# Moving the transposes of the new rows and the store of base and new rows in the first layer of a two-layer graph kernel

## The chip, the cores and the metric

The kernel runs on one core of one Trainium2 chip. The metric is the device time of one execution in microseconds; of several runs the median is taken.

## What is computed

Two message-passing layers run over 50000 nodes of 160 features (64 scalars, 32 vectors of 3) and 50000 edges sorted by their target. Around each stands a layer norm with ReLU and a residual. The first layer, cut to what matters:

```python
h = jnp.maximum(_layernorm(x, axis=-1), 0.0)
xs, xv = s @ W1_s / 8, einsum(v, W1_v) / sqrt(32)          # of h
w = silu(edge_embed @ fc_w1 + fc_b1) @ fc_w2 + fc_b2       # radial weights of an edge
msg = concat([w_ss * xs[src] * sh0, w_vv * dot(xv[src], sh1), w_sv * xs[src] * sh1, w_vs * xv[src] * sh0])
agg = segment_sum(msg, dst) / sqrt(E / 2 / N)
out = agg @ W2 + h @ Wsc
x = x + h + gated(out)                                     # silu of scalars, silu gates on vectors
```

The second layer takes `h = relu(layernorm(x))` of these new rows, two products of it with weights of its own (one to be gathered along edges, one that stays with the node, both called "pre" below), messages, sums, and adds to `x`.

## The kernel before

Each layer takes 205 turns. The nodes lie in ten lanes of 5000; a turn takes two neighbouring lanes, and in each of them 128 edges and the 128 nodes in which they may end. How far a lane got is computed on the chip while it runs (a "lane plan", every third turn of the first 123). All engines run a software pipeline that is written out by hand: `step(T)` of an engine is called once a turn, and `T(k)` is the turn that began k steps ago. So an engine's order within a step is the order of the lines in its `step`, and semaphores hold the engines together.

In the first layer a turn t passes through these steps on TensorE (lines of the kernel before): `transposes` of the gathered and of the own rows (L1559, L1562) at T(1); at T(2) `radial` (L1573) and `edges`, the products of the edges' rows and the radial weights (L1589, L1592, L1596); at T(4) `sums`, the one-hot sums of the messages (L1613); at T(5) `outputs` (L1628, L1635); at T(7) `transposes2` (L1645), which transposes the normalised new rows; at T(8) `pre` (L1657), their products for the second layer. The steps of different turns follow one another on the engine.

ScalarE copies and activates what TensorE made: `copy_hT` (L1419) after `transposes`, `hidden_act` (L1401) after `radial`, `copy_xw` (L1428, then L1435) after `edges`, `copy_agg` (L1455) after `sums`, `gates` (L1464) after `outputs`, `copy_hT2` (L1481) after `transposes2`, `scale_pre` (L1489) after `pre`. `node_h` (L1410) and `node_h2` (L1472) normalise own and new rows. In some turns early in the layer it also converts features of the second layer (L545). It issues one transfer in each turn, the store of base and new rows into `base_tab` (L1517).

VectorE makes statistics, messages and the one-hot (L1195), multiplies by the gates (L1247), and in `residual` (L1154) fills the row buffer `kept`, which has eight slots; it therefore waits until the stores of eight turns before have landed. GpSimd gathers rows (L1066) and takes roots. SyncE is a queue of loads and stores: in a step it loads edges and features (L935, L939) and own rows (L1007) for the turn three ahead, then `store_rows` stores the two new tables of rows (L969), after `scale_pre` of that turn, and then, early in the layer, copies of features (L929, L524). Every third turn it stores the lane plan (L589), for which it waits for VectorE.

`hT2_ps`, the target of `transposes2`, are columns 768 to 1151 of the tile `front_ps`, which is four pieces of 512 columns. It shares the second piece with the target of `transposes` and the third with that of `edges`. So before, TensorE put `transposes2` between `edges` and `transposes`, and `copy_xw` was held until it was done:

```python
                    if not t.serial:
                        hold(act, hT2_done, t.n - 4)
                    act.copy(xw_sb[:, t.half, 0:b, 0:D + W_SS], w_ps[:, 0:b, 0:D + W_SS]).then_inc(xw_copied, 1)
```

In the next step `radial` waits for the second half of that copy (`scaled_ready`), since it writes the same piece.

Of the kernel before, what the change touches and what calls it, by code (L numbers as in the profile page):

```python
# [36 lines left out]
D = MUL0 + VEC  # L37
# [8 lines left out]
PAIR = 2  # L46
PER = LANES // PAIR
NB = STEPS * PER
# [18 lines left out]
KEPT = 3 * D  # L67
# [3 lines left out]
PRE = 8  # L71
# [53 lines left out]
def hold(eng, sem, count):  # L125

    if isinstance(count, int) and count <= 0:
        return
    eng.wait_ge(sem, count)
# [632 lines left out]
def one_layer(nc, ctx, layer, node_rows, edge_rows, new_dram, v):  # L762
    first = layer == 0
# [155 lines left out]
    with nc.Block() as block:  # L919
        @block.sync  # L920
        def _(sp):
# [37 lines left out]
            def store_rows(t):  # L959
                after_neighbour(sp, t)  # L960
                if first and t.n == 0:
                    sp.wait_ge(v["s_pads"], 16)
                if first:
                    sp.wait_ge(ev_ready, t.m * PAIR + PAIR)
                else:
                    sp.wait_ge(rows_ready, t.m + 1)
                for j in range(PAIR):
                    row = stored_node(t, j) + (t.lane + j) * P
                    sp.dma_start(new_dram[bass.ds(row, P), :], kept[:, t.slot, j, 0:D]).then_inc(stored[t.slot], 16)  # L969

            def fetch_second(n):

# [422 lines left out]
        def _(act):  # L1395
# [25 lines left out]
            def copy_xw(t):  # L1421
                b = t.tiles
                act.wait_ge(xw_done, t.n + 1)
                hold(act, msg_ready, t.freed(2))
                if first:
                    if not t.serial:
                        hold(act, hT2_done, t.n - 4)
                    act.copy(xw_sb[:, t.half, 0:b, 0:D + W_SS], w_ps[:, 0:b, 0:D + W_SS]).then_inc(xw_copied, 1)  # L1428
                    act.wait_ge(she_ready, t.n + 1)
                else:  # L1430
                    act.copy(xw_sb[:, t.half, 0:b, D:D + W_SS], w_ps[:, 0:b, 0:W_SS]).then_inc(xw_copied, 1)
                    if t.serial:
                        act.wait_ge(win_in[t.slot], window_loads(t))
                for j in range(b):
                    ins = act.activation(xw_sb[:, t.half, j, D + W_SS:D + WN], w_ps[:, j, xw - SW:xw] if first else w_ps[:, j, W_SS:WN],  # L1435
                                         ACT.Copy, scale=harmonics(t)[:, j, 0:1])
                ins.then_inc(scaled_ready, 1)
# [38 lines left out]
            def copy_hT2(t):  # L1476
                b = t.tiles
                act.wait_ge(hT2_done, t.m + 1)
                wait_hT(act, hT_done, t, PRE - 2)
                hold(act, pre_done, t.freed_m(1))  # L1480
                act.copy(hT2[:, :], hT2_ps).then_inc(hT2_copied, 1)  # L1481

# [9 lines left out]
            def step(T):  # L1492
                if (t := T(0)) and first:
                    second_features.scalar(act, t.n)
                if (t := T(PRE)) and first:
                    copy_hT2(t)
                if (t := T(2)) and first:
                    copy_hT(t)
                if (t := T(3)) and not first:
                    spread(t, 0)  # L1500
                if t := T(4):
                    copy_agg(t)
                if (t := T(2)) and first:
                    hidden_act(t)
                if (t := T(3)) and not first:
                    spread(t, 1)
                if (t := T(7)) and first:
                    node_h2(t)
                if (t := T(1)) and first:
                    node_h(t)  # L1510
                if (t := T(PRE)) and first:
                    scale_pre(t)
                if t := T(5):
                    gates(t)
                if (t := T(PRE)) and first:
                    act.wait_ge(ev_ready, t.m * PAIR + PAIR)
                    act.dma_start(base_tab[t.n], kept[:, t.slot, :, D:KEPT]).then_inc(stored[t.slot], 16)  # L1517
                if t := T(2):
                    copy_xw(t)
                if (t := T(1)) and not first:  # L1520
                    hidden_act(t)
# [23 lines left out]
        def _(pe):  # L1545
# [8 lines left out]

            def transposes(t):
                hold(pe, hT_copied, t.freed(1))
                pe.wait_ge(he_ready, t.n + 1)
                for c in range(PARTS_X):
                    pe.transpose(front[:, c * P:(c + 1) * P], pair_cols(he[:, t.half, c, :, :]), ident[:, :])  # L1559
# [79 lines left out]
            def transposes2(t):  # L1639
                pe.wait_ge(h2_ready, t.m + 1)  # L1640
                hold(pe, hT2_copied, t.freed_m(1))
                wait_hT(pe, hT_copied, t, PRE - 3)
                pe.wait_ge(scaled_ready, t.n + 1 if t.serial else min(t.n + 5, NB))
                for c in range(PARTS_X):
                    ins = pe.transpose(hT2_ps[:, c * NT:(c + 1) * NT], pair_cols(h2[:, c, :, :]), ident[0:NT, 0:NT])  # L1645
                ins.then_inc(hT2_done, 1)
# [15 lines left out]

            def step(T):
                if t := T(4):
                    sums(t, [0] if first else [0, 1])
                if (t := T(2)) and first:
                    radial(t)
                if (t := T(4)) and first:
                    sums(t, [1])
                if t := T(5):  # L1670
                    outputs(t)
                if (t := T(PRE)) and first:
                    pre(t)
                if t := T(2):
                    edges(t)
                if (t := T(7)) and first:
                    transposes2(t)
                if t := T(1):
                    if first:
                        transposes(t)  # L1680
# [116 lines left out]
```

## Time and profile before

| | us |
|---|---|
| median of 3 runs | 2292.04 |
| lowest and highest | 2290.28, 2293.85 |
| the profiled execution | 2290.28 |
| its span, first to last instruction | 2288.5 |
| first layer, quiet part | about 900 to 1440 of the span |
| second layer | from about 1550 |

The profiled execution is the fastest of the three runs. Times in rows are microseconds from the start of its span. PE is TensorE's matmuls and PEld its weight loads, DVE is VectorE, ACT ScalarE, POOL GpSimd; SPq is SyncE's queue and ACTq ScalarE's, where an entry is the issue of a transfer and not the transfer. An fp32 matmul stands in the profile as two loads and two matmuls.

### The profile page before, as it was taken

The numbers are of one execution on the slowest core, as the hardware profiler recorded it, in microseconds if no ns is written. First come the engines' busy times: TensorE is split into PE (matmuls) and PEld (weight loads), VectorE is DVE, ScalarE is ACT, GpSimd is POOL, SyncE is SP. The second block draws the span as 40 slices with busy tenths as digits, with TensorE's granted clock in tenths as the row PEclk, the third lists the DMA queues.
The fourth block names the chain that finished last, engine by engine and source line by source line (L and its number), as shares of the span: only waits on it lengthen the run. The fifth ranks groups of instructions, "written<-read, shape, count | busy, mean of one in ns | idle before, by whom it ended". The sixth has DMA issues, their size and how long they took to land. (4 is left out here: it accounts for less than half of the span.)

```text
span 2288.5 us, 79209 instructions
## 1 busy us (share of the span) xinstructions
PE 2145.7 (94%) x22003; PEld 2027.5 (89%) x22004; DVE 1910.0 (83%) x8636; ACT 1919.0 (84%) x5167; POOL 1570.8 (69%) x1925
## 2 busy tenths in 40 slices
PE   0899999999999999999999999949999999999997
PEld 0788988889998999899999999839999999999996
DVE  5888998889998989989898998717888888888885
ACT  2687888779898989889999999828999999999995
POOL 4876888778888888777777777416555555555551
PEclk9999999999999999999999999959999999999998
DMA  5465557745555555444444454318778777787783
GB/s 162 87 158 146 145 136 196 191 122 137 137 128 125 138 124 139 120 131 134 130 133 134 129 135 129 97 55 223 204 197 207 202 206 199 201 207 199 197 203 95
DMA packets 498819, 351.30 MB, mean 154 GB/s; under 512 B 188108, under 2 KB 484030, under 8 KB 498382
## 3 DMA queue, kind: packets, MB, share of 16 engines
q1 hardware_dynamic: 401007, 209.61, 35.9%
q0 software_dynamic: 41472, 69.42, 14.3%
q10 hardware_dynamic: 55904, 67.22, 8.4%
q8 instruction: 182, 2.98, 0.5%
q14 instruction: 254, 2.08, 0.3%
HBM read 199.00 MB, written 151.77 MB: 153 GB/s over the span
## 5 line engine op out<-in xcount | busy, mean ns | idle before, releaser
L1066 POOL DMA_INDIRECT xg<-table,from_row x411 | 415.5, 1011 | 329.6 <-DVE msg L1239 216.5
L1628 PE MATMUL out_ps<-w_out,aggT 128*128 128x128 f32 (+1 forms) x4932 | 602.1, 272 | 27.8 <-issue 14.3
L1628 PEld LDWEIGHTS out_ps<-w_out,aggT 128*128 128x128 f32 x4932 | 587.0, 193 | 35.0 <-issue 21.6
L1066 POOL DMA_INDIRECT xg<-in_x,win x411 | 474.4, 1154 | 141.1 <-issue 118.5
L1613 PE MATMUL agg_ps<-sel,msg 128*128 128x128 f32 x3708 | 521.5, 283 | 12.3 <-DVE msg L1239 8.3
L1613 PEld LDWEIGHTS agg_ps<-sel,msg 128*128 128x128 f32 x3708 | 460.8, 194 | 15.3 <-DVE msg L1239 13.7
L1444 ACT ACTIVATE msg<-pw,win 128x64 f32<-128x64 f32 x1233 | 345.7, 364 | 5.1 <-DVE pw L1220 5.1
L1455 ACT COPY aggT<-agg_ps 128x768 f32<-128x768 f32 (+1 forms) x310 | 248.1, 800 | 40.3 <-PE agg_ps L1613 15.1
L1079 POOL TENSOR_TENSOR rs<-ve,neghalf 128x4 f32<-128x4 f32 x206 | 252.1, 1224 | 17.2
L1410 ACT ACTIVATE hn<-xn,nmr,rs 128x192 f32<-128x192 f32 x411 | 201.2, 540 | 48.8 <-DVE nmr L1171 48.8
L1489 ACT ACTIVATE kept<-out_ps,a_sb 128x320 f32<-128x320 f32 x410 | 193.7, 524 | 44.2 <-PE out_ps L1657 33.2
L1428 ACT COPY xw_sb<-front_ps 128x512 f32<-128x512 f32 x206 | 120.5, 585 | 107.4 <-PE front_ps L1645 100.6
L1472 ACT ACTIVATE h<-kept,nmr,rs 128x192 f32<-128x192 f32 x411 | 201.8, 546 | 3.6 <-DVE nmr L1287 3.6
L1088 POOL TENSOR_SCALAR ve<-mv 128x2 f32<-128x2 f32 x206 | 75.5, 367 | 174.5 <-DVE mv L1280 162.2
L1657 PE MATMUL out_ps<-w_pre,hT 64*128 64x128 f32 (+1 forms) x2466 | 184.6, 283 | 4.9 <-ACT hT L1481 4.9
L1598 PE MATMUL front_ps<-w_fc,hid 100*128 100x192 f32 x822 | 181.0, 344 | 1.9 <-ACT hid L1403 1.9
L1090 POOL TENSOR_TENSOR rs<-ve,neghalf 128x2 f32<-128x2 f32 x206 | 168.8, 820 | 17.2
L1635 PE MATMUL out_ps<-w_sc,hT 64*128 64x96 f32 (+2 forms) x2466 | 179.7, 279 | 0.0
L1589 PE MATMUL front_ps<-w_lin,hT 64*128 64x64 f32 (+1 forms) x2466 | 172.3, 273 | 6.0 <-ACT hid L1401 2.4
L1419 ACT ACTIVATE hT<-front_ps 128x768 f32<-128x768 f32 x206 | 173.0, 840 | 2.6 <-PE front_ps L1562 2.5
L1195 DVE TENSOR_TENSOR sel<-iota_n,rel 128x256 f32<-128x256 f32 x410 | 171.6, 419 | 0.0
L1635 PEld LDWEIGHTS out_ps<-w_sc,hT 64*128 64x128 f32 x2466 | 156.7, 190 | 13.9
(194 smaller groups left out, 4906.2 us busy)
## 6 DMA issues: line engine op xcount, KB each, us to landing
base_tab<-kept ACTq DMA_DIRECT2D x205, 320.0 KB
kept<-base_tab SPq DMA_DIRECT2D x205, 320.0 KB
xn<-in_x SPq DMA_DIRECT2D x411, 80.5 KB, 2.0
table<-kept SPq DMA_DIRECT2D x410, 80.0 KB
out<-kept SPq DMA_DIRECT2D x410, 80.0 KB
ee_sb<-ee_parts SPq DMA_DIRECT2D x411, 22.5 KB, 1.7
ee_parts<-part SPq DMA_DIRECT2D x45, 196.0 KB
ee_sb<-ee_parts SPq DMA_DIRECT2D x411, 18.0 KB
```

The source lines that it names most:

```text
L1066: pool.indirect_dma_start(out=xg[:, t.slot, j, 0:D], out_offset=None, in_=edge_rows, in_offset=bass.IndirectOffsetOnAxis(ap=at, axis=0)).t ...
L1079: pool.tensor_tensor(rs[:, t.half, :, 0:b], ve[:, :, 0:b], neghalf[:, 0:2 * b].rearrange("p (a b) -> p a b", a=2), ALU.pow).then_inc(rs_re ...
L1410: ins = act.activation(hn[0:NT, t.half, :, j, :], in_parts(xn[0:NT, t.slot, j, :]), ACT.Relu, bias=nmr[0:NT, t.half, j:j + 1], scale=rs[0: ...
L1444: ins = act.activation(msg[:, t.half, j, 1 + c, 0:MUL0], pw[:, j, :], ACT.Copy, scale=harmonics(t)[:, j, 1 + c:2 + c])
L1455: act.copy(aggT[:, t.half, 0:b, :, :], sums_ps[t.half][:, 0:b, 0:BLOCKS * NT].rearrange("p j (k n) -> p j k n", k=BLOCKS)).then_inc(aggT_c ...
L1472: ins = act.activation(h2[:, :, j, :], in_parts(kept[:, t.slot, j, 2 * D:]), ACT.Relu, bias=nmr2[:, t.half, j:j + 1], scale=rs2[:, t.half, ...
L1489: act.activation(kept[:, t.slot, j, 0:2 * D].rearrange("p (k c) -> p k c", k=2), pre_ps[0:NT, j, :, :], ACT.Copy, scale=node_attr(t, j)).t ...
L1598: ins = pe.matmul(w_ps[:, j, :], hid[0:hidden, t.half, j, :], w["fc2_"][:, :], start=True, stop=True)
L1613: ins = pe.matmul(sums_ps[t.half][:, j, k * NT:(k + 1) * NT], flat[:, t.half, j, k * P:(k + 1) * P], sel[:, t.half, j, :], start=not t.ser ...
L1628: ins = pe.matmul(rows[0:NT, j, c0:c1], aggT[:, t.half, j, k, :], w[f"out{k}_"][:, :], start=fresh, stop=True, skip_group_check=not fresh)
L1635: ins = pe.matmul(rows[0:NT, j, c0:c1], hT[r, t.slot, n0:n0 + NT], w["sc"][r, c0:c1], start=False, stop=True, skip_group_check=True)
L1657: ins = pe.matmul(pre_ps[0:NT, j, :, c0:c1], hT2[r, c * NT:(c + 1) * NT], pre_w[r, 2 * c0:2 * c1].rearrange("p (k c) -> p k c", k=2), star ...
```

## The change

It concerns the first layer alone. `transposes2` goes to T(8), behind `sums` and `radial`, and `sums` is no longer split around `radial`. `copy_xw` loses its hold. `copy_hT2` goes behind `hidden_act`. `transposes2` now waits for `copy_hT` of the same step, and `transposes` for `copy_hT2`. The store into `base_tab` goes from ScalarE's queue to the end of `store_rows` on SyncE, which comes at T(9) and has already waited for `scale_pre`.

```diff
@@ store_rows (SyncE)
                 for j in range(PAIR):
                     row = stored_node(t, j) + (t.lane + j) * P
                     sp.dma_start(new_dram[bass.ds(row, P), :], kept[:, t.slot, j, 0:D]).then_inc(stored[t.slot], 16)
+                if first:
+                    sp.dma_start(base_tab[t.n], kept[:, t.slot, :, D:KEPT]).then_inc(stored[t.slot], 16)
@@ copy_xw, copy_hT2, step (ScalarE)
                 if first:
-                    if not t.serial:
-                        hold(act, hT2_done, t.n - 4)
                     act.copy(xw_sb[:, t.half, 0:b, 0:D + W_SS], w_ps[:, 0:b, 0:D + W_SS]).then_inc(xw_copied, 1)
...
                 act.wait_ge(hT2_done, t.m + 1)
-                wait_hT(act, hT_done, t, PRE - 2)
                 hold(act, pre_done, t.freed_m(1))
...
-                if (t := T(PRE)) and first:
-                    copy_hT2(t)
                 if (t := T(2)) and first:
                     copy_hT(t)
...
                 if (t := T(2)) and first:
                     hidden_act(t)
+                if (t := T(PRE)) and first:
+                    copy_hT2(t)
...
-                if (t := T(PRE)) and first:
-                    act.wait_ge(ev_ready, t.m * PAIR + PAIR)
-                    act.dma_start(base_tab[t.n], kept[:, t.slot, :, D:KEPT]).then_inc(stored[t.slot], 16)
@@ transposes, transposes2, step (TensorE)
                 hold(pe, hT_copied, t.freed(1))
+                hold(pe, hT2_copied, t.m if t.serial else t.n - 6)
                 pe.wait_ge(he_ready, t.n + 1)
...
-                wait_hT(pe, hT_copied, t, PRE - 3)
-                pe.wait_ge(scaled_ready, t.n + 1 if t.serial else min(t.n + 5, NB))
+                wait_hT(pe, hT_copied, t, PRE - 2)
+                pe.wait_ge(scaled_ready, t.n + 1 if t.serial else min(t.n + 6, NB))
...
                 if t := T(4):
-                    sums(t, [0] if first else [0, 1])
+                    sums(t, [0, 1])
                 if (t := T(2)) and first:
                     radial(t)
-                if (t := T(4)) and first:
-                    sums(t, [1])
+                if (t := T(PRE)) and first:
+                    transposes2(t)
                 if t := T(5):
                     outputs(t)
...
                 if t := T(2):
                     edges(t)
-                if (t := T(7)) and first:
-                    transposes2(t)
```

What stands in a row on TensorE, from the radial weights of one step to the outputs of the next, before:

```order
L1596 MATMUL front_ps<-w_fc_0,hid 128x192 x2
L1645 MATMUL front_ps<-ident,h 128x128 x3
L1559 MATMUL front_ps<-ident,he 128x128 x3
L1562 MATMUL front_ps<-ident,hn 128x128 x3
L1613 MATMUL agg_ps<-sel,msg 128x128 x3
L1573 MATMUL front_ps<-ee_sb,fc_parts 128x128 x2
L1613 MATMUL agg_ps<-sel,msg 128x128 x3
L1628 MATMUL out_ps<-w_out_0,aggT 128x128
```

and in the changed kernel (its lines from `copy_xw` on are a few lower):

```order
L1593 MATMUL front_ps<-w_fc_0,hid 128x192 x2
L1556 MATMUL front_ps<-ident,he 128x128 x3
L1559 MATMUL front_ps<-ident,hn 128x128 x3
L1610 MATMUL agg_ps<-sel,msg 128x128 x6
L1570 MATMUL front_ps<-ee_sb,fc_parts 128x128 x2
L1642 MATMUL front_ps<-ident,h 128x128 x3
L1625 MATMUL out_ps<-w_out_0,aggT 128x128
```

The transposes of the new rows (`h`) moved from behind the radial weights to behind the radial product, and the sums stand together.

One step of ScalarE, from the gates to the activation of the new rows, before:

```order
L1464 ACTIVATE fe<-out_ps 128x2x96
L1517 DMA base_tab<-kept 256x1x320
L1428 COPY xw_sb<-front_ps 128x2x256
L1435 ACTIVATE xw_sb<-front_ps,she 128x96 x2
L1481 COPY hT<-front_ps 128x384
L1419 ACTIVATE hT<-front_ps 128x768
L1455 COPY aggT<-agg_ps 128x768
L1401 ACTIVATE hid<-front_ps 128x128
L1472 ACTIVATE h<-kept,nmr,rs 128x3x64 x2
```

and in the changed kernel:

```order
L1464 ACTIVATE fe<-out_ps 128x2x96
L1428 COPY xw_sb<-front_ps 128x2x256
L1435 ACTIVATE xw_sb<-front_ps,she 128x96 x2
L1421 ACTIVATE hT<-front_ps 128x768
L1455 COPY aggT<-agg_ps 128x768
L1403 ACTIVATE hid<-front_ps 128x128
L1480 COPY hT<-front_ps 128x384
L1472 ACTIVATE h<-kept,nmr,rs 128x3x64 x2
```

The transfer is gone from the queue, and the copy of the new rows' transposes (the 384 columns) moved behind the hidden activation.

The end of a step on SyncE in the changed kernel, with own rows, the table stores and the store that came:

```order
L1009 DMA xn<-in_x 128x161
L942 ISA
L969 DMA table<-kept 128x160
L942 ISA
L969 DMA table<-kept 128x160
L971 DMA base_tab<-kept 256x1x320
L589 DMA plan<-lane_steps 10x2x1
```

Before, the store of the lane plan (or the next loads) followed the second table store at once.

## Rows read from the trace of the kernel before

**Rows 1.** Busy us (xinstructions) of PE, PEld, DVE, ACT, POOL, then clock, DMA, GB/s.
```profile
1300.00:1400.00 100.00, 99.96 (x1159) 93.10 (x1160) 90.22 (x438) 90.53 (x212) 76.49 (x105) 1.00 0.49 132
```
**Rows 2.** Timeline, 1392 to 1400 us, weight loads: start, duration, instruction, [idle before].
```profile
1395.78 0.31 PEld L1645 LDWEIGHTS front_ps<-ident,h 128*128 128x128 f32 x3 [0.23 <-issue]
...
1396.71 0.75 PEld L1613 LDWEIGHTS agg_ps<-sel,msg 128*128 128x128 f32 x6
1397.63 0.13 PEld L1573 LDWEIGHTS front_ps<-ee_sb,fc_parts 75*128 75x128 bf16 x2 [0.16 <-issue]
1397.71 0.75 PEld L1613 LDWEIGHTS agg_ps<-sel,msg 128*128 128x128 f32 x6
1398.38 1.42 PEld L1628 LDWEIGHTS out_ps<-w_out,aggT 128*128 128x128 f32 x12
```
**Rows 3.** Timeline of the same turn, ScalarE and its queue.
```profile
1395.66 0.33 ACT L1464 ACTIVATE fe<-out_ps 128x192 f32<-128x192 f32 x1
1395.80 0.54 ACTq L1517 DMA_DIRECT2D base_tab<-kept  x1
1396.45 0.59 ACT L1428 COPY xw_sb<-front_ps 128x512 f32<-128x512 f32 x1 [0.47 <-PE front_ps L1645]
1396.93 0.58 ACT L1435 ACTIVATE xw_sb<-front_ps,she 128x96 f32<-128x96 f32 x2
1397.39 0.49 ACT L1481 COPY hT<-front_ps 128x384 f32<-128x384 f32 x1
1397.75 0.84 ACT L1419 ACTIVATE hT<-front_ps 128x768 f32<-128x768 f32 x1
```
**Rows 4.** Timeline of the same turn, matmuls.
```profile
1391.84 1.45 PE L1628 MATMUL out_ps<-w_out,aggT 128*128 128x128 f32 x12
...
1395.33 0.52 PE L1596 MATMUL front_ps<-w_fc,hid 64*128 64x192 f32 x4
...
1398.49 1.45 PE L1628 MATMUL out_ps<-w_out,aggT 128*128 128x128 f32 x12
```
**Rows 5.** Who waited for whom, 900 to 1440 us: us in total, times, longest.
```profile
DVE fe L1247 <- ACT fe L1464: 51.0, 78, 1.4
ACT xw_sb L1428 <- PE front_ps L1645: 39.6, 80, 1.8
```
**Rows 6.** The same view, 520 to 900 us.
```profile
ACT xw_sb L1428 <- PE front_ps L1645: 27.4, 57, 0.7
...
DVE kept L1154 <- DMA table<-kept: 6.0, 6, 2.5
```
**Rows 7.** One line of the second layer, its issues on SyncE: ns min/median/max.
```profile
L1010 SPq DMA_DIRECT2D kept<-base_tab x205: 523/524/1852, 1542.8 to 2243.0; - x103
```
**Rows 8.** Timeline of SyncE's queue, 144.9 to 151.5 us, two table stores.
```profile
144.94 0.92 SPq L969 DMA_DIRECT2D table<-kept  x2
...
151.34 0.36 SPq L969 DMA_DIRECT2D table<-kept  x1
```
**Rows 9.** Who waited for whom, 128 to 200 us, VectorE.
```profile
DVE kept L1154 <- DMA table<-kept: 11.7, 7, 4.0
```
**Rows 10.** SyncE's waits in 200:275, 275:370, 370:520 and 520:900, in this order.
```profile
SPq L589 <- DVE lane_steps L640: 4.8, 2, 2.5
...
SPq L589 <- DVE lane_steps L640: 10.2, 4, 4.1
...
SPq L589 <- DVE lane_steps L640: 7.1, 3, 3.7
...
SPq L589 <- DVE lane_steps L640: 61.3, 19, 4.5
```
**Rows 11.** Timeline, 324 to 327.5 us, ScalarE.
```profile
324.46 2.35 ACT L545 CAST part<-found_i 128x784 bf16<-128x784 f32 x3
```
**Rows 12.** Timeline, 186 to 192 us, weight loads.
```profile
189.07 2.64 PEld L1628 LDWEIGHTS out_ps<-w_out,aggT 128*128 128x128 f32 x12 [3.26 <-issue]
```
**Rows 13.** Busy us by stretch, as rows 1, in the 10.24 us from 189.
```profile
189.00:199.24 10.24, 10.14 (x66) 9.62 (x67) 7.05 (x34) 3.52 (x9) 5.41 (x7) 0.50 0.56 147
```

## The prediction

> **What bounds the kernel now.** I read the busy time by stretches first, then one turn of the first layer on TensorE's weight loads, its matmuls and ScalarE, then who waits for whom, and last SyncE's queue, since the change puts a transfer there.
>
> In the quiet part of the first layer TensorE's matmul row is full: 99.96 of 100 us. Its weight loads fill 93.10, and VectorE, ScalarE and GpSimd are less busy still [rows 1]. So TensorE sets the pace; the question is whether it ever waits. It does, once in each turn. The first six loads of the sums (L1613) start at 1396.71, the second six at 1397.71 and are followed at 1398.38: six take 0.67. The radial product (L1573) could load at 1396.71 + 0.67 = 1397.38 and loads at 1397.63, **0.25 us late** [rows 2]. ScalarE shows what it waits for. The second copy of the edge products (L1435) starts at 1396.93, takes 0.58 and ends at 1397.51, 0.12 before the load. The first copy (L1428) sat idle 0.47 before that, released by the transposes of the new rows, L1645 [rows 3]. The matmuls whose result it copies (L1596) began at 1395.33 and took 0.52: their data was there at 1395.85, 0.60 before the copy began at 1396.45 [rows 4]. So the chain of a turn of 6.65 us (1391.84 to 1398.49, [rows 4]) is: edge products, transposes of new rows, two copies, radial product. The wait of L1428 for L1645 stands 80 times in 900 to 1440 us and 57 times in 520 to 900 [rows 5, 6]: 137 turns.
>
> **The change, part by part.** *The order on TensorE and the hold on the copy.* The transposes go behind the radial product, a turn later; the copy no longer waits for them. The number of loads and matmuls stays, and where six sums, two radial loads and six sums stood there are now twelve, two and three. I take the time of each group as it is, so the 0.25 goes and the turn becomes 6.40: 137 x 0.25 = **-34 us**.
>
> What is late next? The code now makes the transposes wait for the big copy of the same step (L1419, `copy_hT`). Without the hold, L1428 starts at about 1395.89, just after the matmuls and when the gates' activation (L1464, 1395.66 + 0.33) is nearly through. L1435 follows 0.48 later and the next copy 0.46 after that, by the starts in [rows 3]: 1396.83. L1419 takes 0.84 and ends at 1397.67; with the 0.12 seen above the transposes can load at 1397.79. TensorE gets there so: its next group begins where L1645 began, 1395.78; two groups of three loads take 0.65 (L1645 to L1613 is 0.93 with 0.28 for L1645 itself), the sums 2 x 0.67, the radial loads 0.08: 1397.85 [rows 2]. That is 0.06 in hand, close, and the reason for the second rival. The other new waits have more room. The copy of the transposes (L1481, 0.49, [rows 3]) must end before the layer-two products (L1657), and the outputs lie between: L1628 to L1635 and their second part take over 2 us. VectorE waits 51.0 us for the gates in 78 turns, 0.65 each [rows 5], so it stands a turn that is 0.25 shorter.
>
> *The store on SyncE.* It leaves ScalarE's queue, where its issue took 0.54 in each turn (L1517), beside the idle time above [rows 3]. On SyncE a transfer of the same size (L1010, 320 KB the other way) takes 0.52 to issue [rows 7]. Behind it in that queue are the loads for three turns ahead; who waits for it is VectorE's `residual`, which needs the row buffer of eight turns before. What this costs depends on SyncE's spare time. From 128 to 200 us SyncE waits for nothing: one table store begins at 144.94 and the next at 151.34, a turn of 6.40 filled with issues, and VectorE already waits 11.7 us in 7 turns there for late stores [rows 8, 9]. So 72 us, 11 turns at 0.52, cost 5.7. After that its waits are 4.8 us (200 to 275), 10.2 (275 to 370), 7.1 (370 to 520) and 61.3 (520 to 900) [rows 10]. The new issue needs 11 x 0.52 = 5.7, 14 x 0.52 = 7.3, 22 x 0.52 = 11.4 and 57 x 0.52 = 29.6. Over the spare time go 0.9, 0, 4.3 and 0. Together **+11 us** up to 520 us, and I count no gain from the shorter TensorE turn there, since SyncE is then what the turn waits for. The bounds: nothing, if SyncE's lateness stays inside the buffers, and then some 47 more turns could gain 0.25 (-12); or all 58 issues on the path, +30. I take the middle because the stretch without any spare time is measured and the others have some.
>
> The Trainium skill, "DMA: Bandwidth & Descriptors", section "Issuing engines are not separate DMA queues", speaks against this half of the change: transfers started from several engines share the same DMA engines, and what spreading them saves is the time of issue. By it the move gives that saving back on SyncE and speeds up no transfer.
>
> From 520 to 900 the store also lands later behind two table stores. VectorE's wait for stores is 6.0 us in 6 turns there [rows 6]; I let half of that come on top, **+3**. At the end of the layer the last store is issued behind two others instead of beside them: **+1**. While ScalarE converts features (about 2.35 us in one piece, [rows 11]) `copy_hT` is late and now holds the transposes; but TensorE waits in those turns already, and ScalarE has 0.54 less to do: 0.
>
> Sum: -34 + 11 + 3 + 1 = **-19 us**. The profiled execution took 2290.28 us, 1.76 below the median of the three runs, so 2271.3 stands for it and **2273** for the median of runs.
>
> **The rivals.** *TensorE is full: no gain.* For it speaks the matmul row, 99.96 of 100 [rows 1]. Against it: the ends of matmuls overlap, and the gap stands in the weight loads in the same place of every turn, 0.12 behind the same copy. Then -34 falls away and 2290 to 2305 is left.
> The Trainium skill, "Perfetto Trace Analysis", section "Identifying the Most-Contended Engine", calls matmul busy time a poor measure and takes the busy share of the weight loads; by the matmul row the first term would be 0, by the loads up to 6.9% of this stretch is open, and the trace's gap agrees with the second.
>
> *The wait only moves.* If `copy_hT` comes 0.1 to 0.2 us later than I set it, half or more of the 0.25 returns in front of the transposes. For it: 0.06 in hand. Against it: I started L1428 no earlier than its data. With half back the sum is -19 + 17 = -2: 2290, no change.
>
> *SyncE becomes the bound, and the time goes up.* In 520 to 900 SyncE stops in every third turn for the lane plan, 19 times, 61.3 us or 3.2 each [rows 10]; the store takes 3 x 0.52 = 1.6 of it and the shorter turns 0.75, so 0.9 is left. It decides when one issue takes over 0.8, and the longest of its size took 1.852 [rows 7]. Then stores land late through that stretch: 19 times about 1 us, +19, no gain there, the early +11, and stalls like that at 189 us. There VectorE's late store let TensorE idle 3.26 us, and the granted clock then was 0.50 for 10.24 us, its lower level of 1.2 GHz [rows 12, 13]; two more such stretches lose 5 each. With 80 turns gained (-20): -20 + 19 + 11 + 10 = +20, 2312. Against it: the median issue is 0.524, and the wait for the plan is real slack.
>
> *The early stretch costs nothing*, and the wait goes there too: -34 - 12 + 1 = -45, 2247.
>
> **How the numbers follow.** About 0.2%, 4.6 us, is what a measurement can tell from no change. The forecast, 2260 to 2285, has 0.66; the cheap early stretch 0.12; a tail of partial gain, 2285 to 2287, 0.04: faster 0.82. Half of the wait moved, or a small net, 2288 to 2296: 0.08. Slower 0.10: SyncE as the bound 0.07, a full TensorE with the early cost 0.03. The range 2255 to 2291 leaves out about 0.08 below and 0.12 above.
>
> **What would show it.** Right: in 900 to 1440 us a turn of about 6.40; the radial load 1.34 behind the first sum load, with no idle before it; L1428's wait for the transposes gone; no wait of the transposes for `copy_hT` above 0.1; SyncE without waits up to about 275 us and VectorE's wait for stores there grown from 11.7 us; from 520 to 900 SyncE's wait for the plan down to about 20 us. Wrong: a quiet turn still at 6.6, then the first term fails; new stretches at 0.50 clock before 900 us, or VectorE waiting for stores in most turns after 520, then SyncE is the bound.

## The result and the profile after

The changed kernel takes **2329.09 us** (median of 9 runs, 2327.10 to 2339.01), the kernel before 2293.24 in the same comparison: a ratio of **1.0161, 95% interval 1.0140 to 1.0183**. It is 1.6% slower; the forecast was 2273, and its range ended at 2291. The profiled execution took 2327.65 us, its span is 2325.8.

Where the time went is seen from the length of the turns of the first layer. A turn is taken from one start of `copy_agg` on ScalarE's timeline (line L1455 in both kernels) to the next.

| profiled execution | turns 0 to 60 | 60 to 124 | 124 to 203 | clock at 0.50, 75 to 1450 us |
|---|---|---|---|---|
| before | 447.0 | 429.5 | 531.5 | 5 stretches, 44 us |
| changed | 479.2 | 447.7 | 516.3 | 15 stretches, 137 us |
| difference | +32.2 | +18.2 | -15.2 | +10, +92 us |

The clock is the one granted to TensorE, as a share of full speed. So the late turns gained 15 us and the early ones lost 50. First the gain. Busy time by stretch in the changed kernel (stretch, then us and instructions of PE, PEld, DVE, ACT, POOL, clock, DMA, GB/s), the first row against [rows 1], the second against [rows 13]:

```profile
1300.00:1400.00 100.00, 100.00 (x1199) 95.37 (x1198) 93.55 (x456) 91.88 (x217) 76.38 (x109) 1.00 0.52 138
157.75:167.99 10.24, 9.79 (x65) 9.26 (x66) 8.16 (x42) 3.86 (x9) 4.87 (x7) 0.50 0.53 141
60.00:520.00 460.00, 418.86 (x4272) 392.37 (x4271) 359.41 (x1764) 343.00 (x790) 326.40 (x418) 0.89 0.56 139
520.00:940.00 420.00, 403.57 (x4631) 378.01 (x4629) 370.84 (x1861) 358.19 (x843) 340.00 (x439) 0.98 0.51 127
```

A quiet stretch now holds 1198 weight loads and not 1160; from 60 to 520 us the mean clock is 0.89. One quiet turn, weight loads, in the places of [rows 2]:

```profile
1364.97 1.42 PEld L1625 LDWEIGHTS out_ps<-w_out,aggT 128*128 128x128 f32 x12
...
1369.62 1.42 PEld L1610 LDWEIGHTS agg_ps<-sel,msg 128*128 128x128 f32 x12
1370.96 0.21 PEld L1570 LDWEIGHTS front_ps<-ee_sb,fc_parts 75*128 75x128 bf16 x2
1371.13 0.32 PEld L1642 LDWEIGHTS front_ps<-ident,h 128*128 128x128 f32 x3
1371.41 0.75 PEld L1625 LDWEIGHTS out_ps<-w_out,aggT 128*128 128x128 f32 x6
```

The radial product (L1570) loads 1.34 behind the first sum, without a gap, and the transposes (L1642) follow it without one: 1364.97 to 1371.41 is a turn of 6.44. ScalarE in the same turn, against [rows 3]:

```profile
1368.89 0.33 ACT L1464 ACTIVATE fe<-out_ps 128x192 f32<-128x192 f32 x1
1369.14 0.59 ACT L1428 COPY xw_sb<-front_ps 128x512 f32<-128x512 f32 x1
1369.62 0.58 ACT L1435 ACTIVATE xw_sb<-front_ps,she 128x96 f32<-128x96 f32 x2
1370.08 0.82 ACT L1421 ACTIVATE hT<-front_ps 128x768 f32<-128x768 f32 x1
1371.27 0.80 ACT L1455 COPY aggT<-agg_ps 128x768 f32<-128x768 f32 x1 [0.38 <-PE agg_ps L1610]
```

The 0.47 ahead of the first copy is gone. The only idle time of ScalarE that the trace marks in this turn is 0.38 ahead of `copy_agg`.

Now the loss. The moved store's issues on SyncE (ns min/median/max), and who waited for its landing (us, times):

```profile
L971 SPq DMA_DIRECT2D base_tab<-kept x205: 524/543/1973, 109.0 to 1540.4; - x103
...
  DVE kept L1156: 70.4, 52
```

VectorE's `residual` waits 70.4 us for it, 52 times, where it waited 30.7 us for stores before; in 520 to 900 us the wait of [rows 6] has become

```profile
DVE kept L1156 <- DMA base_tab<-kept: 25.4, 25, 3.8
```

though SyncE's own waits in that stretch, against the 61.3 of [rows 10], still leave it 32 us:

```profile
SPq L589 <- DVE lane_steps L640: 32.4, 16, 3.3
```

One such wait in full. SyncE's queue (start, duration):

```profile
149.22 0.82 SPq L939 DMA_DIRECT2D ee_sb<-ee_parts  x1
150.25 0.87 SPq L1009 DMA_DIRECT2D xn<-in_x  x2
151.37 0.92 SPq L969 DMA_DIRECT2D table<-kept  x2
152.34 0.58 SPq L971 DMA_DIRECT2D base_tab<-kept  x1
152.97 0.85 SPq L929 DMA_DIRECT2D ee_parts<-ee_parts  x1
```

and VectorE and TensorE behind it:

```profile
157.08 0.56 DVE L1156 TENSOR_TENSOR kept<-xn,hn 128x384 f32<-128x384 f32 x1 [3.61 <-DMA base_tab<-kept]
...
157.63 0.47 DVE L1259 TENSOR_TENSOR kept<-kept,fe 128x320 f32<-128x320 f32 x1
...
158.17 0.72 PEld L1625 LDWEIGHTS out_ps<-w_out,aggT 128*128 128x128 f32 x3 [3.23 <-issue]
```

The base store goes out last of the stores, at 152.34. `residual` stands from 153.47 to 157.08; the new rows (L1259) wait behind it, and in the code `outputs` waits for them, since they free its PSUM rows: TensorE idles 3.23 and loads 0.07 after they end. The granted clock falls to 0.50, the level of 1.2 GHz, within that gap, and stays there for 10.24 us. That turn takes 14.3 us. In turns 2 to 123 there are 13 turns of 10 us or more, and they stand 86 us above 6.45 each; before there were 4, with 28. Of the 15 stretches at 0.50, ten begin at or just behind such a gap ahead of `outputs` after a late store (4 of 5 before); three, from 345 to 407 us, begin behind gaps of 2.2 to 2.4 us ahead of the moved transposes (L1642), which wait for `copy_hT`.

### The profile page after: what moved, and what is told of

Read it like the earlier page. It is cut to its first block and busy times, and to the rows that moved or that the text cites. A ratio compares the mean times of both kernels' runs of the same rounds, so it can differ in the third digit from the quotient of the medians.

```text
span 2325.8 us, 79208 instructions
## 1 busy us (share of the span) xinstructions
PE 2159.8 (93%) x22003; PEld 2060.8 (89%) x22004; DVE 1910.2 (82%) x8636; ACT 1906.0 (82%) x5167; POOL 1539.4 (66%) x1925
## 5 line engine op out<-in xcount | busy, mean ns | idle before, releaser
L1625 PE MATMUL out_ps<-w_out,aggT 128*128 128x128 f32 (+1 forms) x4932 | 613.8, 276 | 48.6 <-issue 31.1
L1625 PEld LDWEIGHTS out_ps<-w_out,aggT 128*128 128x128 f32 x4932 | 596.4, 196 | 60.7 <-issue 39.9
L1068 POOL DMA_INDIRECT xg<-in_x,win x411 | 458.2, 1115 | 140.9 <-issue 120.4
L1610 PE MATMUL agg_ps<-sel,msg 128*128 128x128 f32 x3708 | 488.8, 284 | 13.1 <-DVE msg L1241 10.0
L1455 ACT COPY aggT<-agg_ps 128x768 f32<-128x768 f32 (+1 forms) x310 | 248.1, 800 | 108.3 <-PE agg_ps L1610 97.1
L1081 POOL TENSOR_TENSOR rs<-ve,neghalf 128x4 f32<-128x4 f32 x206 | 235.2, 1142 | 17.2
L1654 PE MATMUL out_ps<-w_pre,hT 64*128 64x128 f32 (+1 forms) x2466 | 190.6, 290 | 3.2 <-ACT hT L1480 1.7
L1632 PE MATMUL out_ps<-w_sc,hT 64*128 64x96 f32 (+2 forms) x2466 | 185.9, 285 | 0.0
L1586 PE MATMUL front_ps<-w_lin,hT 64*128 64x64 f32 (+1 forms) x2466 | 178.5, 280 | 5.2 <-ACT hid L1403 2.4
L1586 PEld LDWEIGHTS front_ps<-w_lin,hT 64*128 64x128 f32 x2466 | 166.9, 201 | 6.3 <-issue 3.7
L1156 DVE TENSOR_TENSOR kept<-xn,hn 128x384 f32<-128x384 f32 x206 | 114.2, 554 | 70.8 <-DMA base_tab<-kept 70.4
## 6 DMA issues: line engine op xcount, KB each, us to landing
ee_sb<-ee_parts SPq DMA_DIRECT2D x411, 22.5 KB, 1.7
```

The lines of the kernel that those rows point to most:

```text
L1068: pool.indirect_dma_start(out=xg[:, t.slot, j, 0:D], out_offset=None, in_=edge_rows, in_offset=bass.IndirectOffsetOnAxis(ap=at, axis=0)).t ...
L1081: pool.tensor_tensor(rs[:, t.half, :, 0:b], ve[:, :, 0:b], neghalf[:, 0:2 * b].rearrange("p (a b) -> p a b", a=2), ALU.pow).then_inc(rs_re ...
L1455: act.copy(aggT[:, t.half, 0:b, :, :], sums_ps[t.half][:, 0:b, 0:BLOCKS * NT].rearrange("p j (k n) -> p j k n", k=BLOCKS)).then_inc(aggT_c ...
L1586: pe.matmul(lin_ps[:, j, c0:c1], hT[r, t.slot, c * P:(c + 1) * P], w["lin"][r, c0:c1], start=True, stop=True)
L1610: ins = pe.matmul(sums_ps[t.half][:, j, k * NT:(k + 1) * NT], flat[:, t.half, j, k * P:(k + 1) * P], sel[:, t.half, j, :], start=not t.ser ...
L1625: ins = pe.matmul(rows[0:NT, j, c0:c1], aggT[:, t.half, j, k, :], w[f"out{k}_"][:, :], start=fresh, stop=True, skip_group_check=not fresh)
```

## The experiments

Each ratio is to the kernel before on the same chip, with its 95% interval; an amount of us given beside a ratio is that share of some 2293. An edit is against the kernel that its heading starts from: the changed kernel where nothing else is said, the kernel before where it says old order. Declarations are not shown. A turn table of all versions follows the last experiment. It holds one profiled execution each, and executions of one version differ (2275 to 2294 us for the store ahead of `copy_agg`, whose profiled one took 2275); the ratios are taken over all runs.

### The halves apart

**The store back on ScalarE, in its old place; the new order stays.**

```diff
-                if first:
-                    sp.dma_start(base_tab[t.n], kept[:, t.slot, :, D:KEPT]).then_inc(stored[t.slot], 16)
                 if t := T(5):
                     gates(t)
+                if (t := T(PRE)) and first:
+                    act.wait_ge(ev_ready, t.m * PAIR + PAIR)
+                    act.dma_start(base_tab[t.n], kept[:, t.slot, :, D:KEPT]).then_inc(stored[t.slot], 16)
                 if t := T(2):
                     copy_xw(t)
```

> The changed kernel with the store of the base and new rows back on ScalarE, between the gates and the copy of the edge products. Theory A (the store on SyncE lands late, VectorE's residual waits for it, the outputs on TensorE stall, and the granted clock falls to 0.50): VectorE's wait for stores is back near 30 us in the first layer (70.4 in the changed kernel, 30.7 before), and stretches at 0.50 are back to 5 to 7 (15 in the changed kernel). Rival B (the new order costs the early turns, since the transposes now wait for copy_hT behind the casts): stretches at 0.50 stay at 12 or more. Both: ScalarE has 6.02 us of work in a turn and the issue takes 0.54 more, so a quiet turn is 6.5 to 7.0 and not 6.45; the time is 2285 to 2350, by that turn.

Measured: 1.0234 (1.0205 to 1.0264). The wait for stores falls to 22.5 us and the stretches at 0.50 to 9, but every quiet turn takes 6.96. ScalarE's timeline, one turn:

```profile
1300.19 0.33 ACT L1462 ACTIVATE fe<-out_ps 128x192 f32<-128x192 f32 x1
1300.34 0.54 ACTq L1514 DMA_DIRECT2D base_tab<-kept  x1
1300.97 0.58 ACT L1426 COPY xw_sb<-front_ps 128x512 f32<-128x512 f32 x1 [0.45 <-issue]
```

The issue stands between the gates and the copy, and the copy waits 0.45 for it. In the old order that time lay beside the copy's wait for the transposes. Now the copies behind it come later, `copy_hT` among them, and the transposes wait for that in each of the 43 turns from 1100 to 1400 us:

```profile
PE front_ps L1643 <- ACT hT L1419: 15.1, 43, 1.1
```

So in this place the store takes back more than the order gives.

**The store on SyncE alone; old order, hold kept.**

```diff
-                if (t := T(PRE)) and first:
-                    act.wait_ge(ev_ready, t.m * PAIR + PAIR)
-                    act.dma_start(base_tab[t.n], kept[:, t.slot, :, D:KEPT]).then_inc(stored[t.slot], 16)
...
+                if first:
+                    sp.dma_start(base_tab[t.n], kept[:, t.slot, :, D:KEPT]).then_inc(stored[t.slot], 16)
```

> The kernel before with only the store moved to SyncE, behind the two table stores; TensorE's order and the hold on the copy stay. Theory A: the quiet turn stays at 6.65, VectorE waits 60 us or more for stores, 12 or more stretches at 0.50 clock, and the time is 2320 to 2355 (before plus 30 to 60). Rival B: 2285 to 2297, as before, with 5 or 6 stretches at 0.50.

Measured: 1.0175 (1.0145 to 1.0205), some 40 us. The quiet turn is 6.64, VectorE's wait 72 us, 10 stretches at 0.50 (12 had been expected). The moved store by itself loses as much as the whole change, which has the order's gain in it.

**An issue on SyncE that nobody waits for; store on ScalarE, old order.**

```diff
+                if first:
+                    sp.dma_start(spare_tab[t.n], zeros[:, 0:16].unsqueeze(1).to_broadcast([P, PAIR, 16])).then_inc(spare_in, 16)
```

> The kernel before, and in each turn of the first layer one more transfer on SyncE behind the two table stores, of as many rows (256) but 64 bytes each, from a constant to a scratch table; nothing waits for it before the layer's end. Theory A (what costs is that the store that gates the residual lands late): under half of what the moved store costs, 0 to +15 us. Rival C (the issue time on SyncE alone is what costs, by pushing loads and table stores back): as much as the moved store, +30 to +60 us.

Measured: 1.0105 (1.0080 to 1.0130), some 24 us: between the two theories. More than half of the loss comes with an issue that nobody waits for. The loads and table stores behind it go later: VectorE's wait for the table stores grows from 31 to 60 us. The issue takes 543 ns in the median, as the store's does, and the load of the transfer engines hardly changes: their mean busy share from 60 to 520 us is 0.59 here and 0.59 before.

### Where the queue loses it

**All three stores at the head of SyncE's step.**

```diff
+                if first and (t := T(PRE + 1)):
+                    store_rows(t)
                 t = T(-AHEAD)
...
-                if t := T(PRE + 1 if first else 7):
+                if not first and (t := T(7)):
                     store_rows(t)
```

(`LATE` is 8 here, so that the registers of a turn's nodes fit the earlier place.)

> The changed kernel with all three stores of a turn issued at the head of SyncE's step, ahead of the wait for the lane plan and of the loads. Theory A: VectorE's wait for stores falls from 70.4 to under 25 us, the stretches at 0.50 from 15 to 8 or fewer, the time to 2265 to 2290. Rivals B and C: SyncE issues as much and TensorE's order is the same, so 2320 to 2335, as the changed kernel.

Measured: 1.0116 (1.0089 to 1.0144). From 520 to 940 VectorE's wait for stores is 1.7 us where the changed kernel has 28.0, so the place in the queue decides this wait. Yet the time fell by 10 us only, with intervals that touch: turns 60 to 124 take 444.2, and something else holds them (below).

**The lane plan's two transfers behind the loads and stores.**

```diff
                 if (u := T(0)) and first:
-                    lanes.sync(sp, u.n)
+                    if u.n < 4:
+                        lanes.sync(sp, u.n)
...
                     store_rows(t)
+                if (u := T(0)) and first and u.n >= 4:
+                    lanes.sync(sp, u.n)
```

> The changed kernel with the store and spread of the lane plan moved on SyncE from the head of the step to behind the loads and the three stores. Theory A as refined (SyncE's idle time of 61 us was no room for the store, since it stands in the queue ahead of loads and stores, which then come late together): VectorE's wait for stores in 520 to 940 falls from 28 us to 10 or less, and the time by 6 to 16, to 2313 to 2323, with little change before 520. If the place of the wait does not matter and only the sum of issues does: 2325 to 2333.

Measured: 1.0116 (1.0074 to 1.0158), 10 us under the changed kernel's ratio, with intervals that overlap. VectorE's wait from 520 to 940 is in the changed kernel

```profile
DVE kept L1156 <- DMA base_tab<-kept: 28.0, 28, 3.8
```

and here, with the same number of issues,

```profile
DVE kept L1159 <- DMA base_tab<-kept: 1.2, 1, 1.2
```

SyncE's 61.3 us of idle time were not room for the store: it idled ahead of the loads and stores of the same step, waiting for the plan, and they came late together.

**The feature casts behind `copy_hT2` (the rival cause).**

```diff
-                if (t := T(0)) and first:
-                    second_features.scalar(act, t.n)
...
                     copy_hT2(t)
+                if (t := T(0)) and first:
+                    second_features.scalar(act, t.n)
```

> The changed kernel with ScalarE's feature casts moved from the head of its step to behind copy_hT2, so that copy_hT and with it the transposes no longer stand behind them. Rival B (the casts ahead of copy_hT cost the early turns): the waits of L1642 for copy_hT between 320 and 425 us (9.7 us in 6 turns) go, the three stretches at 0.50 from 345 to 407 us with them, and the time falls by 15 to 30, to 2300 to 2315. Theory A: those stalls go but the ones behind late stores stay, and the casts only delay the gates and the next copies: a fall of 0 to 12, 2317 to 2332.

Measured: 1.0125 (1.0088 to 1.0162). Between 320 and 425 us the matmuls' wait for `copy_hT` was

```profile
PE front_ps L1642 <- ACT hT L1421: 9.1, 5, 2.3
```

in the changed kernel, and here

```profile
PE front_ps L1642 <- ACT hT L1421: 1.3, 3, 0.5
```

The stalls went and the time hardly did (0.4% by the ratios, whose intervals overlap); 16 stretches at 0.50 remain. In the same stretch the matmuls of `outputs` now wait 5.3 us for `copy_agg`, so the casts also delay something in the new place. That they are not the cause of the loss shows better in the next version: there they stand where they stood, the transposes wait 11.8 us for `copy_hT` from 60 to 520 us, and turns 0 to 60 take 445.4 beside 447.0 before.

### The store on ScalarE, in an idle place

**Just ahead of `copy_agg`, a turn later; new order, nothing on SyncE.**

```diff
-                if first:
-                    sp.dma_start(base_tab[t.n], kept[:, t.slot, :, D:KEPT]).then_inc(stored[t.slot], 16)
...
+                if (t := T(PRE + 1)) and first:
+                    act.wait_ge(ev_ready, t.m * PAIR + PAIR)
+                    act.dma_start(base_tab[t.n], kept[:, t.slot, :, D:KEPT]).then_inc(stored[t.slot], 16)
                 if t := T(4):
                     copy_agg(t)
```

> The changed kernel with the store on ScalarE, one turn later and just ahead of copy_agg, where ScalarE waits for the sums 0.4 to 0.5 us in each quiet turn. Theory A: without the store on SyncE the early turns cost at most some 10 us more than before, a quiet turn is 6.45 to 6.6 (not 6.96 as with the store between gates and copy_xw), stretches at 0.50 are 5 to 9, and the time is 2270 to 2300. Rival B (the order costs the early turns): 2310 or more. If ScalarE's issue is on the path wherever it stands, the quiet turn is again above 6.8 and the time 2335 or more.

Measured: **0.9951 (0.9930 to 0.9971)**, the order's gain without the store's loss. The quiet turn is 6.45 with the issue in it:

```profile
1304.53 0.52 ACTq L1498 DMA_DIRECT2D base_tab<-kept  x1
1304.67 0.82 ACT L1419 ACTIVATE hT<-front_ps 128x768 f32<-128x768 f32 x1
1305.86 0.80 ACT L1453 COPY aggT<-agg_ps 128x768 f32<-128x768 f32 x1 [0.37 <-PE agg_ps L1611]
```

The wait ahead of `copy_agg` is 0.37, as without the store: the issue lies beside `copy_hT`. The changed kernel's ratio is 0.021 higher, 48 us, and the only difference in the code is the queue that the store stands in, and with it its place there.

**The same with an issue on SyncE that nobody waits for**, small (256 rows of 64 bytes, the edit as above) and full (1280 bytes):

> The same version with the store on ScalarE, and in each turn on SyncE the small transfer from a constant (256 rows of 64 bytes) that nothing waits for. Theory A1 (SyncE's time of issue is what costs, in the new order as in the old, where it cost 22): 15 to 25 over the version without it, ratio to before 1.002 to 1.007. Theory A2 (the issue cost only together with the old order's turns; what costs in the new one is the landing of the store that gates): under 8 over it, ratio up to 0.999.

> As the run with the small transfer that nothing waits for, beside the store on ScalarE, but with rows of 1280 bytes, as many bytes as the store. The changed kernel stands 2.1% above the version with the store on ScalarE, the small transfer 1.2%. If the rest is the landing of a store that gates the residual, the bytes change nothing: ratio to before 1.004 to 1.010. If the rest is the load of the transfer engines (here even with twice the bytes of the changed kernel's store): 1.014 to 1.020.

Measured: 1.0070 (1.0042 to 1.0099) and 1.0119 (1.0077 to 1.0162). Over 0.9951 the small one costs 27 us, 2 over the 25 at the upper end of the first of the two theories: an issue that nobody waits for costs in the new order too. The transfer engines' busy share from 60 to 520 us is 0.58 with it and 0.60 without. The full rows lie between the two expectations, with intervals that overlap: how the other 21 us divide between the bytes and the landing of a store that gates `residual` stays open.

**The change from step 124, or from 62, on only; before that the kernel before** (shown against the changed kernel).

```diff
+SWITCH = 124
...
-                if first:
+                if first and t.n + PRE >= SWITCH:
                     sp.dma_start(base_tab[t.n], kept[:, t.slot, :, D:KEPT]).then_inc(stored[t.slot], 16)
...
-                    sums(t, [0, 1])
+                    sums(t, [0, 1] if not first or turned(T) else [0])
```

(and the old order on TensorE and ScalarE for the steps before).

> Both halves of the change from step 124 on only, when SyncE is through with features and lane plans; before it the old order and the store on ScalarE. Theory A (the whole loss is in the turns in which SyncE has little room, and the order itself gains 0.20 a turn): turns 124 to 203 take 516, as in the changed kernel, those before as in the kernel before, so 15 less than before: 2274 to 2283. If the gain needs something else from the early turns, no change from before.

> The same with the switch at step 62, after the feature work and ahead of two thirds of the lane plans. Theory A in the form that SyncE's issue and landing cost here too (the changed kernel lost 18 from turn 60 to 124, the moved store alone 12): 2285 to 2300, 8 to 18 above the switch at 124. If the loss there is only carried over from the first 60 turns: 2262 to 2272, 10 under the switch at 124. If GpSimd, with the lane look-up in every third turn, holds the turn: about as with 124, 2272 to 2284.

Measured: 0.9939 (0.9915 to 0.9962) and 1.0028 (1.0007 to 1.0049), 20 us apart, with intervals that do not meet. So the loss from turn 60 to 124 arises there, and is not carried over from the first 60.

### What holds turns 60 to 124

**The store ahead of `copy_agg`, with the casts late, and with the lane plan behind the stores** (edits as above):

> The store on ScalarE ahead of copy_agg (the version that took 2289 beside 2298 before), and the feature casts behind copy_hT2. There the transposes still wait 11.8 us in 7 turns for copy_hT, and two stretches at 0.50 follow (328 and 376 us). If those waits are on the path and the late stores hid them in the changed kernel, 8 to 16 less than without the edit: ratio to before 0.988 to 0.992. If the casts cost the same wherever they stand, no change: 0.993 to 0.997.

> The version with the store on ScalarE ahead of copy_agg, and the lane plan's transfers behind loads and stores on SyncE. VectorE's wait for stores there is 20.3 us up to 520 and 13.8 from 520 to 940. Theory A as refined: the 13.8 falls under 5 and the time by 3 to 10, ratio to before 0.990 to 0.994. Otherwise no change, 0.994 to 0.997.

Measured: 0.9949 (0.9925 to 0.9974), no change, and 0.9982 (0.9960 to 1.0003), no gain either (the intervals overlap), though VectorE waits for no store from 520 to 940. Every third turn, the one with the lane look-up on GpSimd, is 7.9 in the second of them, and the mean of three, 6.9, is longer than before. Busy time in that version:

```profile
640.00:760.00 120.00, 113.92 (x1341) 106.26 (x1339) 107.93 (x545) 102.34 (x241) 105.76 (x128) 1.00 0.49 127
```

and GpSimd's groups in the same stretch (busy us, mean ns, idle time ahead of them):

```profile
L1069 POOL DMA_INDIRECT xg<-in_x,win x36 | 43.7, 1214 | 9.5 <-issue 9.5
L1082 POOL TENSOR_TENSOR rs<-ve,neghalf 128x4 f32<-128x4 f32 x18 | 31.9, 1770 | 1.5
L1093 POOL TENSOR_TENSOR rs<-ve,neghalf 128x2 f32<-128x2 f32 x17 | 13.8, 810 | 1.4
L584 POOL DMA_INDIRECT lane_ahead<-in_dst_flat,lane_steps x6 | 6.7, 1122 | 1.3 <-issue 1.3
```

GpSimd's 105.76 busy and the 14.3 idle ahead of its groups fill the 120 us. Of the idle time 10.8 is issue, and the rest stands in gaps too short for the trace to name a releaser: it waits for nobody that the trace shows.

**GpSimd's copy of the node attribute left out, in the version just shown (lane plan behind the stores).** The attribute is set to one, so the rows come out wrongly scaled.

```diff
-                if not t.serial:
-                    pool.tensor_copy(a_sb[:, t.n, :], xn[:, t.slot, :, D]).then_inc(attr_kept, 1)
+                if not t.serial and t.n == 0:
+                    pool.memset(a_sb[:, :, :], 1.0).then_inc(attr_kept, 1)
...
-                    act.wait_ge(attr_kept, t.n + 1)
+                    act.wait_ge(attr_kept, 1)
```

> The version with the store on ScalarE and the lane plan behind the stores, in which turns 60 to 124 take 442.6 us though VectorE waits for no store: every third is 7.9 and not 6.45. GpSimd's copy of the node attribute (0.27 a turn) is left out, and the attribute is set to one, so the rows are scaled wrongly. If GpSimd is what bounds these turns (its work and issues there fill its row): three turns take 0.8 to 0.9 less, turns 60 to 124 some 15 to 19 less, and the ratio to before falls from 0.998 to 0.987 to 0.993. If the lane plan's chain through VectorE and the memory is what bounds them: no change, 0.996 to 1.000.

Measured: 0.9858 (0.9831 to 0.9886), below the range expected. Turns 60 to 124 take 417.2 us, 25 less than 442.6; the third turn is 6.5 to 6.8. That is more than the copy's 0.27 a turn: GpSimd's power on 128x4 tiles (L1082) also took 1435 ns in the mean from 520 to 940 us, and 1753 without the edit. GpSimd is the bound of these turns once TensorE's turn is 6.45 and no store is late.

**VectorE's `scales2` later in its step, store ahead of `copy_agg`.**

```diff
-                if (t := T(7)) and first:
-                    scales2(t)
...
                     new_rows(t)
+                if (t := T(7)) and first:
+                    scales2(t)
```

> The version with the store on ScalarE (0.9951 of before), and VectorE's scales2, which waits for GpSimd's second power in the turns with a lane look-up (8.3 us in 7 turns from 520 to 940), moved from behind the gated vectors to behind the new rows, about 1 us later in the step. If that wait is on the path: 4 to 10 us less, ratio 0.991 to 0.994. If GpSimd is full there, the wait moves to the next thing it makes: 0.994 to 0.997.

Measured: **0.9905 (0.9875 to 0.9936)**, 2268.5 us: the lowest ratio of a version that computes all of it, though its interval touches that of the store ahead of `copy_agg` alone. Turns 60 to 124 take 424.9.

| version | ratio | turns 0 to 60 | 60 to 124 | 124 to 203 | VectorE's wait for stores, 60 to 520, 520 to 940 |
|---|---|---|---|---|---|
| before | 1 | 447.0 | 429.5 | 531.5 | 24.8, 6.0 |
| changed | 1.0161 | 479.2 | 447.7 | 516.3 | 39.9, 28.0 |
| order, store in the old place | 1.0234 | 467.8 | 445.2 | 555.2 | 22.5, 0 |
| store on SyncE, old order | 1.0175 | 475.9 | 441.8 | 529.9 | 46.4, 22.3 |
| issue on SyncE, old order | 1.0105 | 462.8 | 444.0 | 533.1 | 43.7, 16.8 |
| stores first | 1.0116 | 461.8 | 444.2 | 515.2 | 30.5, 1.7 |
| plan behind | 1.0116 | 473.0 | 435.7 | 517.1 | 40.3, 1.2 |
| casts late | 1.0125 | 482.6 | 453.5 | 516.4 | 52.8, 31.6 |
| store ahead of `copy_agg` | 0.9951 | 445.4 | 429.8 | 515.2 | 20.3, 13.8 |
| store ahead of `copy_agg`, small issue on SyncE | 1.0070 | 467.9 | 434.5 | 515.2 | 38.0, 20.2 |
| store ahead of `copy_agg`, full issue on SyncE | 1.0119 | 480.3 | 436.5 | 516.4 | 40.0, 16.4 |
| store ahead of `copy_agg`, casts late | 0.9949 | 449.3 | 430.6 | 515.2 | 21.9, 8.6 |
| store ahead of `copy_agg`, plan behind | 0.9982 | 449.7 | 442.6 | 516.8 | 24.0, 0 |
| store ahead of `copy_agg`, plan behind, no attribute copy | 0.9858 | 448.5 | 417.2 | 517.0 | 21.1, 0 |
| store ahead of `copy_agg`, `scales2` late | 0.9905 | 442.4 | 424.9 | 516.5 | 26.5, 9.9 |
| change from step 124 on | 0.9939 | 450.7 | 437.1 | 517.3 | 21.6, 9.6 |
| change from step 62 on | 1.0028 | 452.8 | 457.6 | 518.0 | 31.4, 32.3 |

## Why the prediction was wrong

- **The turn (-34): mechanism right, size over twofold too large.** The radial product's 0.25 went, and no wait took its place in the quiet turn; it fell to 6.45 and not 6.40: the radial loads now take 0.17 where I took 0.08, which is more than the difference. With 0.20 a turn, turns 124 to 203 gave 15. The 57 turns of 520 to 900 gave nothing even with the store off SyncE (429.8 beside 429.5). With no store late, the lane look-up on top of GpSimd's turn holds every third turn there, and I had looked for the next late thing in a quiet turn alone, where GpSimd is busy 76 of 100 us [rows 1].
- **The store on SyncE (+11 and +3): the step that failed.** Against the store in an idle place of ScalarE it costs 48 us; beside the kernel before, turns 0 to 60 take 32 longer, where I had +11, and turns 60 to 124 take 18 longer, where I had a gain and +3. I compared its issues with SyncE's spare time per stretch and charged only what lay over. But this time is a wait inside the queue, ahead of the loads and stores of the same step. A store behind it, three issues deep, lands after VectorE wants its buffer although the queue idles 32 us in that stretch; with the plan's wait put behind, the wait for stores from 520 to 940 falls from 28.0 to 1.2. The wait from 60 to 520 stays (40.3 beside 39.9): there the price in the next bullet adds to it.
- **What a late store costs was priced too low as well.** I charged the lateness itself, and for that +11 was not far off: from 60 to 520 us VectorE's wait for stores grew by 15 (24.8 to 39.9). But in the trace a wait of 3.61 becomes a TensorE gap of 3.23 and then 10.24 us at 0.50, and the turn takes 14.3 and not 6.45. Rows 12 and 13 showed this once before the change; I kept it for a rival.
- **The casts (0): right in the sum, though not without effect.** The new stalls of up to 2.3 us are there, and three stretches at 0.50 begin behind them; moving the casts gains nothing clear of noise, with the store on SyncE or off it (0.9949 beside 0.9951). The +1 at the layer's end is too small for these runs to tell.
- **The rivals.** *SyncE becomes the bound*, with 0.07, comes nearest: late stores, stalls, half clock. Its condition was wrong: the median issue is 0.543, not over 0.8, and most of the loss lies in turns 0 to 60, where I had the sum at +11. *TensorE is full* and *the wait only moves* fall by the quiet turn of 6.45; the wait does move, 0.35 a turn, when the store's issue stays in its old place. *The early stretch costs nothing* falls by the 32 us of turns 0 to 60.

The Trainium skill, "DMA: Bandwidth & Descriptors", section "Issuing engines are not separate DMA queues", says that spreading transfers over engines saves only the time of issue, usually small beside the transfer. The trace agrees with both parts: 27 of the 48 us come with the issue of a small transfer, and the store issued at 152.34 took 0.58 to issue, while VectorE's wait for its landing ended at 157.08. That the issue time is small did not make it cheap: 0.54 a turn on a queue whose order others wait for cost 27 us; in an idle place of another queue the store's issue left the quiet turn at 6.45.

## What to carry to other kernels

As the lane plan's wait showed, a queue's idle time is room for a new transfer only if it lies behind the work that others wait for; read in order of time what stands ahead of the landing that gates somebody, and compare that landing with the moment its buffer is wanted. Where one engine's wait is taken away, look for the next bound in every stage that the turn runs through, not in the quietest one. Before an issue is moved to another queue, look for an idle place on its own: here it was a few instructions further on, beside a copy and ahead of 0.38 us of waiting.

## What was not expected of the hardware

GpSimd's power on a 128x4 tile took 1753 ns in the mean from 520 to 940 us in the version where GpSimd fills its row (1770 in the shorter stretch of the rows above), 1281 in the kernel before and 1204 in the version with `scales2` late, the same instruction on the same shape. The profile's spans on GpSimd are rough, but the three differ by up to 46%. The versions differ, among other things, in what VectorE does at that moment; whether that is the reason was not tried.
